# Softmax maxima and subtraction over two quarters at once, from a two-bank PSUM tensor that holds one pair of quarters

### What is the reference?

```python
x = x + time_mixing(layernorm(x))                 # RWKV scan over the tokens
x = x + cross_attention(layernorm(x), ctx_768)    # 16 heads of 8, 77 context tokens of 96 channels
x = x + experts(layernorm(x))                     # 8 experts 128 -> 512 -> 128, entmax gates, all of them computed

# the cross attention, per batch
scores = einsum('bhid,bhjd->bhij', q, k) * hd ** -0.5      # 16 heads x 128 queries x 77 keys
attn = softmax(where(mask, scores, -max), axis=-1)
out = einsum('bhij,bhjd->bhid', attn, v) @ Wo
```

### What does the change do?

The two score banks become one PSUM tensor of two banks. The maxima and the subtraction run once for each pair of quarters, over both banks, on the odd quarter; on the even quarter VectorE does nothing. The semaphore `scores_read` counts pairs, and a quarter's scores may be written once the whole pair before has been subtracted. The ring of maxima is twice as wide. The order tables of all five engines are replaced; the numbers of steps stay the same on TensorE (697) and ScalarE (592). The first lines of two of the tables show what changed there:

```diff
     "tensor": {
-        "scores": (23, 25, 34, 39, 43, 46, 50, 56, 89, 92, 97, 98, 104, 109, 112, 121, 178, 181, ...
+        "scores": (30, 31, 35, 36, 45, 46, 52, 54, 92, 93, 97, 98, 107, 108, 117, 118, 180, 181, ...
     "vector": {
-        "peak": (52, 54, 70, 72, 75, 77, 80, 85, 120, 122, ...
+        "peak": (None, 56, None, 67, None, 71, None, 76, None, 113, ...
...
-        smax = sb("smax", [P, 2, QH])
+        smax = sb("smax", [P, 2, PAIR])
...
-        bank_s = [ps("bank_s0"), ps("bank_s1")]
+        banks_s = ctx.enter_context(nc.psum_tensor("bank_s", [P, 2, 512], F32))
+        bank_s = [banks_s[:, 0, :], banks_s[:, 1, :]]
...
             def scores(st):                                   # ScalarE
                 u = NQ * START[st[1]] + st[2]
-                act.wait_ge(scores_read, u // 2 * 2 + 2)
+                act.wait_ge(scores_read, u // 2 + 1)
...
             def peak(st):                                     # VectorE
                 u = NQ * START[st[1]] + st[2]
+                if u % 2 == 0:
+                    return
                 dve.wait_ge(scores_full, u + 1)
-                s = bank_s[u % 2][:, 0:SQ].rearrange("p (h m) -> p h m", m=M)
-                done(st, v.tensor_reduce(smax[:, u % 2, :], s, AX_X, ALU.max))
+                s = banks_s[:, :, 0:SQ].rearrange("p q (h m) -> p q h m", m=M)
+                done(st, v.tensor_reduce(smax[:, u // 2 % 2, :].rearrange("p (q h) -> p q h", q=2), s, AX_X, ALU.max))
 
             def scores(st):                                   # VectorE
                 u = NQ * START[st[1]] + st[2]
-                s = bank_s[u % 2][:, 0:SQ].rearrange("p (h m) -> p h m", m=M)
+                if u % 2 == 0:
+                    return
+                s = banks_s[:, :, 0:SQ].rearrange("p q (h m) -> p q h m", m=M)
                 after(("peak", st[1], st[2]))
 
                 if u >= PROBS:
-                    dve.wait_ge(exp_ready, (u - PROBS) // 2 * 2 + 2)
-                v.tensor_tensor(gaps[:, u % PROBS * QH:(u % PROBS + 1) * QH, :], s,
-                                smax[:, u % 2, :].rearrange("p (h o) -> p h o", o=1).broadcast_to([P, QH, M]),
+                    dve.wait_ge(exp_ready, u - PROBS + 1)
+                k = u // 2 % 2
+                v.tensor_tensor(gaps[:, k * PAIR:(k + 1) * PAIR, :].rearrange("p (q h) m -> p q h m", q=2), s,
+                                smax[:, k, :].rearrange("p (q h o) -> p q h o", q=2, o=1).broadcast_to([P, 2, QH, M]),
                                 ALU.subtract).then_inc(scores_read, 1)
...
                 if n >= 2:                                    # TensorE, scores
-                    pe.wait_ge(scores_read, n - 1)
+                    pe.wait_ge(scores_read, n // 2)
...
                 if n >= G * NS - FT:                          # TensorE, down
-                    pe.wait_ge(scores_read, NQ * B)
+                    pe.wait_ge(scores_read, NQ * B // 2)
```

More of the change, by code:

```diff
@@ L121 @@
     "sync": {
[L122 to L128, removed]
+        "load": (0, 4, 6, 10, 11, 13, 14, 15, 16, 18, 22, 29, 32, 33, 36, 37),
@@ L129 @@
+        "replicate": (1, 2, 3, 12, 20, 26, 27, 28, 35, 40, 41, 47, 57, 58, 59, 63),
+        "keys": (5, 8, 17, 21, 30, 34, 43, 48, 50, 54, 56, 64, 67, 71, 72, 78),
+        "stack": (7, 9, 19, 24, 31, 42, 44, 49, 51, 55, 60, 65, 68, 74, 75, 79),
+        "query": (None, 23, 38, 45, 52, 61, 66, 76),
+        "ask": (None, 25, 39, 46, 53, 62, 70, 77),
+        "store": (69, 73, 80, 81, 82),
     },
     "gpsimd": {
-        "stats0": (0, 1, 2, 3, 7, 8, 17, 18),
-        "exponent": (None, 4, None, None, None, 10, None, None, None, 14, None, None, None, 22, None, None, None, 30,
-            None, None, None, 98, None, None, None, 125, None, None, None, 134, None, None),
@@ L134 @@
[L134 to L138, removed]
[5 rows of a table removed]
+        "stats0": (0, 1, 3, 4, 7, 8, 17, 38),
+        "exponent": (None, 2, None, None, None, 9, None, None, None, 14, None, None, None, 23, None, None, None, 31,
+            None, None, None, 98, None, None, None, 119, None, None, None, 137, None, None),
@@ L144 @@
+        "denominator": (5, 13, 19, 28, 75, 113, 129, 147),
+        "split": (6, 10, 12, 15, 16, 18, 20, 22, 24, 26, 37, 41, 44, 51, 60, 69),
+        "stats1": (11, 21, 47, 72, 96, 125, 144, 157),
+        "stats2": (25, 27, 55, 56, 81, 89, 103, 106, 124, 139, 149, 153, 179, 188, 189, 194),
+        "hidden": (29, 30, 32, 33, 34, 35, 36, 39, 40, 42, 43, 45, 48, 49, 50, 52, 53, 54, 57, 58, 59, 61, 62, 63,
[5 rows of a table added]
             202, 203, 204, 205, 206, 208, 209, 210, 211, 212, 213, 214, 215, 216, 217, 218, 219, 220, 221, 222, 223,
@@ L145 @@
             224, 225, 226, 227, 228),
-        "support": (41, 77, 114, 164, 207),
+        "support": (46, 71, 116, 163, 207),
     },
     "scalar": {
[L149 to L167, removed]
@@ L168 @@
-        "hidden": (76, 77, 81, 83, 84, 85, 90, 92, 94, 103, 106, 110, 119, 121, 125, 130, 133, 134, 135, 142, 143,
[7 rows of a table removed]
-        "down": (86, 87, 88, 89, 99, 100, 101, 102, 126, 127, 128, 129, 137, 138, 139, 140, 148, 149, 150, 151, 157,
[5 rows of a table removed]
+        "turn0": (0, 9, 11, 23, 27, 38, 82, 327),
+        "key": (1, 14, 22, 37, 69, 240, 291, 344),
+        "value": (2, 10, 16, 35, 79, 265, 311, 357),
+        "receptance": (3, 21, 24, 34, 70, 271, 302, 352),
+        "exp": (4, 5, 6, 7, 17, 18, 25, 28, 32, 33, 43, 44, 53, 64, 65, 72, 75, 85, 127, 161, 263, 264, 267, 272,
+            329, 330, 337, 338, 354, 360, 388, 389),
@@ new lines @@
+        "keys": (8, 15, 19, 55, 76, 105, 131, 215, 227, 278, 282, 339, 358, 407, 415, 458),
+        "split": (12, 13, 20, 30, 31, 41, 45, 51, 63, 66, 74, 98, 104, 128, 136, 154),
+        "turn1": (26, 62, 135, 195, 245, 336, 386, 428),
+        "query": (29, 67, 141, 198, 248, 340, 390, 431),
+        "scores": (36, 39, 46, 47, 50, 52, 56, 58, 91, 92, 96, 97, 106, 107, 113, 115, 166, 167, 173, 176, 179, 180,
+            184, 185, 228, 229, 238, 239, 244, 249, 250, 254, 283, 292, 293, 294, 303, 309, 317, 318, 359, 368, 369,
+            372, 377, 379, 391, 392, 418, 419, 438, 439, 447, 451, 459, 467, 475, 476, 481, 493, 495, 496, 499, 507),
@@ new lines @@
+        "turn_probs": (40, 42, 48, 49, 54, 57, 59, 60, 94, 95, 99, 100, 114, 116, 118, 119, 174, 175, 178, 181, 183,
+            186, 192, 194, 231, 236, 242, 243, 247, 252, 253, 260, 295, 296, 297, 298, 310, 313, 323, 324, 366, 371,
+            374, 378, 384, 385, 399, 400, 421, 441, 442, 448, 453, 456, 466, 470, 480, 482, 494, 498, 500, 502, 508,
+            512),
+        "turn_heads": (61, 68, 126, 132, 191, 213, 255, 266, 314, 346, 393, 405, 464, 489, 509, 517),
+        "turn2": (71, 73, 144, 151, 206, 224, 270, 281, 331, 376, 403, 410, 484, 513, 516, 523),
@@ L182 @@
+        "hidden": (77, 78, 80, 81, 83, 84, 86, 93, 101, 102, 103, 112, 117, 120, 121, 129, 130, 133, 134, 142, 143,
[7 rows of a table added]
+        "down": (87, 88, 89, 90, 108, 109, 110, 111, 122, 123, 124, 125, 137, 138, 139, 140, 147, 148, 149, 150, 157,
[5 rows of a table added]
             526, 527, 535, 536, 537, 538, 543, 544, 545, 546, 551, 552, 553, 554, 558, 559, 560, 561, 567, 568, 569,
@@ L185 @@
     "tensor": {
[L186 to L207, removed]
@@ L208 @@
-        "turn2": (76, 77, 159, 162, 232, 258, 313, 325, 384, 436, 468, 479, 569, 607, 613, 621),
-        "hidden": (80, 81, 84, 86, 90, 93, 96, 99, 102, 105, 115, 116, 125, 132, 138, 139, 142, 147, 150, 155, 156,
[7 rows of a table removed]
-        "router": (83, 169, 333, 493, 624),
-        "down": (88, 91, 94, 95, 100, 101, 107, 108, 117, 122, 127, 128, 145, 146, 149, 153, 157, 160, 164, 165, 170,
[7 rows of a table removed]
-        "gated": (140, 151, 154, 166, 184, 209, 227, 230, 250, 272, 293, 315, 335, 346, 356, 367, 378, 393, 408, 425,
-            449, 463, 488, 506, 521, 524, 545, 563, 577, 617, 626, 634, 643, 652, 663, 672, 679, 688, 691, 696),
+        "turn0": (0, 5, 10, 22, 23, 34, 86, 381),
@@ new lines @@
+        "key": (1, 11, 20, 33, 73, 272, 335, 397),
+        "warm": (2, 8, 9, 15, 16, 19, 25, 28, 29, 39, 40, 41, 49, 53, 57, 61, 70, 76, 78, 79),
+        "value": (3, 7, 12, 32, 83, 304, 358, 413),
+        "receptance": (4, 18, 21, 27, 74, 311, 350, 405),
+        "context": (6, 13, 17, 56, 80, 113, 145, 242, 260, 319, 325, 390, 414, 474, 478, 538),
+        "mixed": (14, 42, 112, 164, 250, 373, 423, 477),
+        "turn1": (24, 65, 150, 218, 284, 387, 447, 495),
+        "query": (26, 69, 154, 223, 288, 391, 451, 503),
@@ new lines @@
+        "scores": (30, 31, 35, 36, 45, 46, 52, 54, 92, 93, 97, 98, 107, 108, 117, 118, 180, 181, 186, 187, 193, 194,
+            202, 203, 254, 255, 265, 267, 274, 275, 283, 285, 316, 317, 330, 331, 345, 349, 360, 361, 411, 412, 420,
+            421, 429, 430, 439, 440, 479, 480, 490, 497, 509, 510, 526, 529, 536, 541, 559, 560, 568, 573, 584, 586),
```

(81 more changed lines are left out.)

### Where does the old version spend its time?

How to read it: one execution, slowest core, us unless ns; L and a number is a source line. 1 busy time by engine, 2 the same in 40 slices (tenths; PEclk the granted TensorE clock), 3 DMA queues, 4 the chain that set the end, 5 groups by cost and what they waited for, 6 DMA issues and landing times.

```text
span 355.6 us, 7197 instructions
## 1 busy us (share of the span) xinstructions
PE 330.1 (93%) x2058; PEld 287.8 (81%) x2058; DVE 263.6 (74%) x767; ACT 285.7 (80%) x653; POOL 251.1 (71%) x296
## 2 busy tenths in 40 slices
PE   3686898998989999999999999999999998999995
PEld 2464787898879999998888888888888886888884
DVE  6999999889898887889897867887445425857213
ACT  3345576988989998888988888879888984999993
POOL 2677675976986674666889657867576664899883
PEclk9899999999999999999999999999999999999998
DMA  6547284532511324233015033133011000000000
GB/s 193 119 139 165 72 181 123 132 84 77 146 7 49 99 69 107 53 84 64 3 46 136 21 64 89 23 78 100 30 48 47 0 2 0 1 31 1 3 0 30
DMA packets 32647, 24.16 MB, mean 68 GB/s; under 512 B 23136, under 2 KB 27584, under 8 KB 32608
## 3 DMA queue, kind: packets, MB, share of 16 engines
q1 hardware_dynamic: 32608, 23.70, 26.4%
HBM read 17.67 MB, written 6.01 MB: 67 GB/s over the span
## 4 chain that ended last, share of the span: by engine, by line
PE 69%; POOL 10%; DVE 9%; issue 7%; ACT 4%; DMA 1%; DVEq 0%; POOLq 0%; ACTq 0%
PE bank_z L1405 7%; PE bank_z L1406 7%; PE bank_y L1433 7%; PE bank_z L1407 7%; PE bank_y L1435 7%; PE bank_y L1434 7%; PE bank_o L1354 5%; POOL hid_lo L638 4%; PE bank_m L1337 4%; PE bank_m L1447 3%; PE bank_s L1328 2%; POOL rstd L649 2%; PE bank_o L1358 2%; POOL w_lo L624 2%; PE bank_m L1305 1%
## 5 line engine op out<-in xcount | busy, mean ns | idle before, releaser
L638 POOL TENSOR_TENSOR hid_lo<-hid,hid_hi 128x512 fp32r<-128x512 f32 (+1 forms) x160 | 171.7, 1085 | 54.4 <-ACT hid L850 51.2
L846 ACT ACTIVATE hid_hi<-bank_z,pk 128x512 fp32r<-128x512 f32 (+1 forms) x160 | 96.8, 605 | 13.6 <-PE bank_z L1407 7.0
L850 ACT ACTIVATE hid<-bank_z,pk 128x512 f32<-128x512 f32 (+1 forms) x160 | 96.8, 605 | 0.9 <-POOL hid_lo L638 0.7
L1405 PE MATMUL bank_z<-x_hi,w_lo 128*128 128x512 f32 (+1 forms) x160 | 62.3, 389 | 1.8 <-DVE x_lo L973 1.1
L1433 PE MATMUL bank_y<-hid_hi,w_lo 128*128 128x512 f32 (+1 forms) x156 | 60.1, 385 | 0.3 <-POOL hid_lo L638 0.2
L1221 DVE SCALAR_TENSOR_TENSOR resid<-bank_m,gates,resid 128x128 f32<-128x128 f32 x126 | 36.2, 344 | 27.0 <-PE bank_m L1447 26.5
L1406 PE MATMUL bank_z<-x_lo,w_hi 128*128 128x512 f32 (+1 forms) x160 | 56.1, 351 | 0.0
L1407 PE MATMUL bank_z<-x_hi,w_hi 128*128 128x512 f32 (+1 forms) x160 | 55.9, 349 | 0.0
L1435 PE MATMUL bank_y<-hid_lo,w_hi 128*128 128x512 f32 (+1 forms) x156 | 54.2, 347 | 0.0
L1434 PE MATMUL bank_y<-hid_hi,w_hi 128*128 128x512 f32 (+1 forms) x156 | 54.0, 346 | 0.0
L1122 DVE TENSOR_REDUCE smax<-bank_s 128x4 f32<-128x308 f32 x64 | 29.7, 471 | 17.3 <-PE bank_s L1328 17.2
(11 more groups left out here) (147 smaller groups left out, 670.1 us busy)
## 6 DMA issues: line engine op xcount, KB each, us to landing
k_stack<-k_spill SPq DMA_DIRECT2D x16, 308.0 KB, 3.8
w_raw<-w SPq DMA_DIRECT2D x16, 256.0 KB, 3.0
q_stack<-q_spill SPq DMA_DIRECT2D x7, 384.0 KB, 3.5
k_stack<-k_spill SPq DMA_DIRECT2D x16, 154.0 KB, 3.9
q_spill<-q_parts SPq DMA_DIRECT2D x7, 256.0 KB, 2.2
k_spill<-k_parts SPq DMA_DIRECT2D x64, 19.2 KB, 1.7
resid<-x SPq DMA_DIRECT2D x8, 128.0 KB, 3.1
k_spill<-hid SPq DMA_DIRECT2D x3, 308.0 KB, 2.6
```

The costliest lines, as they stand in the source:

```text
L638: nc.gpsimd.tensor_tensor(hid_lo[:, i % HIDS, 0:n], hid[:, i % HS, 0:n], hid_hi[:, i % HIDS, 0:n].bitcast(F32), ALU.subtract).then_inc(hid ...
L846: nc.scalar.activation(hid_hi[:, i % HIDS, 0:n], z, ACT.Relu, bias=bias)
L850: nc.scalar.activation(hid[:, i % HS, 0:n], z, ACT.Relu, bias=bias).then_inc(hid_ready, 1)
L1405: mm(z, w1_lo[:, at], hi, start=True, stop=False)
```

### What were the times without the change?

| | before |
|---|---|
| time, median of 3 runs (lowest, highest) | 357.85 us (357.31, 359.12) |
| the profiled execution: its own time, its span | 357.42 us, 355.6 us |
| TensorE matmul busy | 330.1 us, 93% of the span |
| TensorE weight load busy | 287.8 us, 81% |
| ScalarE busy | 285.7 us, 80% |
| VectorE busy | 263.6 us, 74%, 767 instructions |
| GpSimd busy | 251.1 us, 71% |
| maxima over the scores, VectorE | 64 instructions, 29.7 us |
| subtraction of the maxima, VectorE | 64 instructions, 29.7 us |

### What was predicted before the run?

The prediction took TensorE to bound the middle and VectorE the first 45 us. From 357.85 us it took 2 for six early pairs and added 0.5 for single buffering: about 356.3, taken as 356.0, range 351.5 to 360.0.

### Faster or slower?

About level: a run takes 0.43% less time than it did.

| | before | after |
|---|---|---|
| time, median (lowest, highest), 9 runs each | 357.84 us (357.31, 359.12) | 356.54 us (355.98, 357.02) |
| after / before | | 0.9957, 95% interval 0.9944 to 0.9970 |
| the profiled execution: its own time, its span | 357.42, 355.6 us | 356.52, 354.7 us |
| TensorE matmul busy | 330.1 us | 330.4 us |
| VectorE busy, instructions | 263.6 us, 767 | 261.5 us, 703 |

The kernel is 0.43% faster by this ratio, and 1.3 us by the two medians. The gain is not one of the clock alone: in executions at the same mean granted clock of 0.999, before took 357.87 and 357.88 us and after 355.98 to 356.52 us. These are VectorE's groups of the page after, which answer to the first two lines of the earlier trace rows.

What follows compares the result with a forecast made beforehand.

Steps and rivals of the forecast that it cites:

- TensorE bounds the middle: From 180 to 225 us, TensorE's matmuls cover all 45.00 us, VectorE is busy 35.37; little VectorE saving reaches the end.
- 0.34 us saved for each pair, 11 us in all: VectorE's maxima and subtractions: merging two quarters saves about 0.34 us a pair, about 11 of 263.6 us over 32 pairs.
- Six early pairs where VectorE holds the others up, worth 2 us: First 45 us, VectorE busy 40.85 us, TensorE 29.72: some six pairs at 0.34 us each shorten the time by 2 us.
- Single buffering costs 0.5 us, since the new order hides it: Between pairs, scores wait for the whole previous pair; other matmuls stand between, so TensorE loses about 0.5 us.
- The way to the other side: Half of 31 passages between pairs each hold TensorE 0.2 us: 3 us, no early gain, about 361 us; no separate chance.
- the band of 0.5% to either side: Whole kernel: time after the change within 0.5% of before, chance 0.30; faster 0.46, slower 0.24.

### Why was the prediction right in its number, and where its steps failed?

The main cause of the 1.3 us is the new order of the engines' steps, not the merging of instructions. With the new order alone, with narrow instructions and two banks in turn, the kernel took 356.73 us, 0.9944 of before (0.9919 to 0.9969), where the full change took 356.54 us, 0.9957 (0.9944 to 0.9970). With the wide instructions and single-buffered banks in the old order it took 388.87 us. (The ratios are over all executions and differ a little from the quotients of medians.)

- **That TensorE bounds the middle and that little of VectorE's time lies on the path: right.** TensorE's matmul busy time is 330.1 us before and 330.4 us after, and from 180 to 225 us they cover all 45.00 us in both.
- **0.34 us saved for each pair, 11 us in all: too large, and put to the wrong thing.** The prediction summed the lengths of the four instructions, 1.90 us a pair, against 1.56 us for the two wide ones. From its start to the start of what follows, a pair took 1.80 us before and takes 1.54 us now, so 0.26 us are saved, 8.3 us over 32 pairs. And two narrow maxima followed by two narrow subtractions also take 1.54 us. What shortens the pair of narrow instructions is that most neighbours no longer depend on each other, so that each starts while the one before it ends, and this comes with the order. The prediction took each instruction's full length as its cost, in which this overlap doesn't show.
- **Six early pairs where VectorE holds the others up, worth 2 us: failed.** In the prediction this step carried the gain. With the maxima and subtractions shortened to 0.40 us each in the old order (over 59 of the 77 keys), a pair took 1.50 us on VectorE, and the kernel took 357.40 us beside 358.03, a ratio of 0.9988 (0.9964 to 1.0011): 2 us are ruled out, and about half a microsecond is left for it by the executions at full clock. VectorE was 91% busy in the first 45 us, yet part of what was saved became waiting for scores, 20.8 us instead of 17.3. Whether the shorter pair is worth more in the new order was not measured.
- **Single buffering costs 0.5 us, since the new order hides it: as far as can be told, right.** Under the new order with narrow instructions, single buffering measured 0.9943 and two banks in turn 0.9944; the three executions of each at a mean clock of 1.000 took 355.21 to 355.57 us and 354.43 to 354.79 us, which would be a cost of 0.8 us. TensorE's wait for the subtraction did grow from 1.3 to 4.0 us, but its 3.0 us piece at 100 us is there with two banks in turn as well (2.6 us): there VectorE is busy with twelve small instructions for the gates.
- **The way to the other side, TensorE held up at half of the passages from pair to pair, 361 us: not taken, and under-priced.** In the order of before, wide instructions on single-buffered banks cost 31 us: TensorE waited 18.2 us for the subtraction instead of 1.3, and its matmuls were busy 344.2 us instead of 330.1, as the granted clock fell behind the waits (0.60 from 80 to 90 us). The prediction priced the waits alone and had no term for the clock.
- **What the prediction left out:** a gain of the order by itself, which it gave no term. With the new order for only the first 60 us, and narrow instructions and two banks in turn, the kernel was 0.9983 of before (0.9972 to 0.9994), so some 0.6 us come from there; the rest needs the order behind it. In the trace, after is 16 matmuls ahead at 100 us, about 2 us, and 3 ahead at 120 us. Which moves behind 60 us bring their part stays open, and so does what TensorE's wait of 3.0 us for the subtraction at 100 us gives back: with VectorE's twelve gate instructions moved from ahead of four pairs to behind them the wait shrank to 0.3 us, but others of 3.9 us came and the kernel took 359.32 us.

That the number came out right, 356.0 against 356.54 us, is luck: the 2 us put down to VectorE stood in place of a gain of the order of about the same size. The measured gain of 0.43% lies just within the band of 0.5% to either side, to which the prediction gave 0.30.

### What carries over to other kernels?

Before merging two instructions of an in-order engine into one to save the fixed cost, look at the start-to-start times, not at the lengths: neighbours that don't depend on each other already overlap, and putting them side by side may bring all that merging would. When a change of buffering comes with a new order, time the new order with the old buffering too, or the order's gain is put down to the change that came with it. An engine that is 91% busy in a stretch isn't proof that shortening its work there moves the end.

### What did the runs show of the hardware?

- One VectorE instruction read two neighbouring PSUM banks at no extra price that the traces show: 616 columns over two banks took 789 and 797 ns, where 308 columns in one bank took 471 and 474, and a wide maximum and subtraction took 1.54 us to the start of the next instruction, as did four narrow ones.
- VectorE's instructions on 128x2 elements took 0.72, 0.69 and 1.19 us near 99 to 101 us, and the same three took 0.16 us each when, with the chain moved behind the four pairs, they ran at 109 us with GpSimd idle. Beside the slow ones GpSimd ran these (start, length):

```profile
98.81 1.47 POOL L639 TENSOR_TENSOR hid_lo<-hid,hid_hi 128x256 fp32r<-128x256 f32 x2 [0.67 <-ACT hid L851]
100.23 1.26 POOL L625 TENSOR_TENSOR w_lo<-w_raw,w_hi 128x512 fp32r<-128x512 f32 x1
```

  The slow lengths match one of GpSimd's instructions each (the x2 row is two of about 0.73 us). The Trainium skill, "SBUF — State Buffer", section "SBUF: two separate sides", says that a VectorE operation with two SBUF inputs and a GpSimd operation that reads SBUF exclude each other for a whole instruction; the three have two SBUF inputs, so the traces agree.
- After a stop of 3.0 us TensorE's granted clock fell in one execution (0.66 from 100 to 110 us, a mix of its two levels) and stayed at full speed in another (1.00), though both kernels had the same stop at the same place; TensorE had been busy 8.99 of the 10 us up to 100 us in both. Of the new order with narrow instructions and two banks in turn, the three executions at a mean clock of 1.000 took 354.43 to 354.79 us, and the two at 0.988 took 357.64 and 357.73 us, about 3 us more. The clock isn't all of the spread: one at 0.999 took 356.73 us.
